# First value projection in the prologue, three weight rows per partition, and other places for the raw output weight

## The diff under test

The value projection of pair 0 moves into the prologue, and pair 0 gets a list of steps of its own, with the statistics (L) and the normalisation (A) of the next pair behind P1 and P2. The contexts and Wv are loaded first. Wk, Wv and Wq are loaded with three consecutive rows to a partition, one transfer for each matrix or group of heads, so each k or q tile is written into place by two operations (columns of heads 0 to 2, and of head 3) on ScalarE and on VectorE, and a v tile goes to every third column. The raw output weight lies over qT1, pT, oT and the beginning of dq_q, so quantised block 0 is loaded after the four stores of output weights, and the raw zero points move to the other half of dq_q.

```diff
 PRO_STEPS = """
-    i10 l a k0 i6 H2 H3 H0 H1 k1 i8 z K0 k2 y Z q0 K1 q1 K2 q2 Q0.0 v0 Q0.1 v1 Q0.2 v2 q3 S8 q4 q5 Q1.0 E8 R8
-    q6 q7 Q1.1 q8 q9 S9 q10 q11 E9 o6 o7 o8 t Q1.2 o9 o10 o11 o0 o1 o2 o3 o4 o5""".split()
+    H2 i8 v0 v1 v2 i2 H3 l V2 a V3 H0 H1 k0 k1 k2 z V0 y q0 q1 V1 Z q2 q3 K0 q4 q5 K1 q6 q7 K2 q8 Q0.0 o6 Q0.1 o7 Q0.2
+    o8 S8 o9 q9 E8 R8 o10 q10 q11 S9 o11 E9 o0 o1 o2 t o3 o4 o5 Q1.0 Q1.1 Q1.2""".split()
+FIRST_STEPS = """
+    R1
+    P0 Q2.0 S2 D0 O0 E2 R2 Q2.1
+    P1 Q2.2 S3 D1 O1 E3 Y0 R3 L
+    P2 Q3.0 Q3.1 S4 D2 O2 E4 Y1 R4 A
+    P3 Q3.2 H0 S5 D3 O3 E5 Y2 R5
...
 PAIR_STEPS = """
     V0 V1 R1 L V2 V3 A
     P0 Q2.0 S2 D0 O0 E2 R2 Q2.1
...
-WARM_UP = 14
+WARM_UP = 8
...
+        def heads_cols(wT, part, group, t):
+            at = group * QT * P
+            return wT[:, part, :, at:at + QT * P].rearrange("p c (b n) -> p c b n", b=QT)[:, :, :, t * TAIL:(t + 1) * TAIL]
+        def tail_cols(wT, part, group, t):
+            at = group * QT * P + t * P + HD
+            return wT[:, part, :, at:at + TAIL]
+        def v_cols(part, t):
+            return wvT[:, part].rearrange("p c (n t) -> p c n t", t=QT)[:, :, :, t]
...
+            sp.dma_start(xin[:, 2], ctx[0]).then_inc(ctx_first, 16)
+            sp.dma_start(wv_raw[:], Wv.rearrange("(p t) d -> p t d", t=QT)).then_inc(wv_in, 16)
+            sp.dma_start(xin[:, 3], ctx[1]).then_inc(ctx_in, 16)
             for m in range(2):
                 sp.dma_start(xin[:, m], x[m]).then_inc(x_first[m], 16)
-            load_wk(0)
...
+            sp.dma_start(wk_raw[:], Wk.rearrange("(p t) d -> p t d", t=QT)).then_inc(wk_in, 16)
...
+                rows = Wq[kv * GROUP * HD:(kv + 1) * GROUP * HD]
+                sp.dma_start(wq_raw[:, kv * QT:(kv + 1) * QT], rows.rearrange("(p t) d -> p t d", t=QT)).then_inc(wq_in[kv], 16)
+            sp.dma_start(wo_raw[:], Wo.rearrange("(b p) e -> p b e", p=P)).then_inc(wo_in, 16)
...
-            raw_block(0)
             raw_block(1)
             for kv, stored in ((2, wo_stored[0]), (3, wo_stored[1]), (0, wo_there[0]), (1, wo_there[1])):
                 store_wo(kv, stored)
+            raw_block(0)
...
-                        dst, t = {"k": wkT, "v": wvT, "q": wqT}[job[0]], int(job[1:])
-                        high(done, bank, dst[:, HIGH, :, t * P:(t + 1) * P], shape=by_chunk)
+                        high(done, bank, v_cols(HIGH, int(job[1:])), shape=by_chunk)
+                    elif job[0] in "kq":
+                        wT, (g, t) = wkT if job[0] == "k" else wqT, divmod(int(job[1:]), QT)
+                        act.wait_ge(ring_full, done)
+                        tile = by_head(ring_bank(bank))
+                        nc.scalar.activation(tail_cols(wT, HIGH, g, t), tile[:, :, QT], ACT.Copy)
+                        nc.scalar.activation(heads_cols(wT, HIGH, g, t), tile[:, :, 0:QT], ACT.Copy).then_inc(ring_high, 1)
...
                     if steps is PRO_STEPS and job[0] == "K":
-                        needs.append(f"k{job[1]}")
+                        needs.append("k2")
+                    if steps is PRO_STEPS and job[0] == "V":
+                        needs += ["v2", f"H{job[1]}"]
                     if steps is PRO_STEPS and job[0] == "Q":
-                        needs.append(f"q{int(job[1]) * QT + int(job[3])}")
+                        needs.append(f"q{int(job[1]) * QT + QT - 1}")
```

More of the change, by code:

```diff
@@ L70 @@
 PRO_STEPS = """
-    i10 l a k0 i6 H2 H3 H0 H1 k1 i8 z K0 k2 y Z q0 K1 q1 K2 q2 Q0.0 v0 Q0.1 v1 Q0.2 v2 q3 S8 q4 q5 Q1.0 E8 R8
-    q6 q7 Q1.1 q8 q9 S9 q10 q11 E9 o6 o7 o8 t Q1.2 o9 o10 o11 o0 o1 o2 o3 o4 o5""".split()
+    H2 i8 v0 v1 v2 i2 H3 l V2 a V3 H0 H1 k0 k1 k2 z V0 y q0 q1 V1 Z q2 q3 K0 q4 q5 K1 q6 q7 K2 q8 Q0.0 o6 Q0.1 o7 Q0.2
[6 more added lines that the diff above has]
+    P3 Q3.2 H0 S5 D3 O3 E5 Y2 R5
+    P4 H1 H2 S6 H3 D4 O4 E6 Y3 R6
+    P5 Q0.0 Q0.1 S7 D5 O5 E7 Y4 R7 Q0.2
+    P6 K0 K1 D6 K2 O6 P7 Y5 O7 D7 S8 Y6 Q1.0 E8 Q1.1 Y7 R8 Q1.2 S9 E9""".split()
 PAIR_STEPS = """
@@ L92 @@
 GU_EARLY = 2
-WARM_UP = 14
+WARM_UP = 8
 W_EARLY = 2
 def steps_of(i):
-    return PRO_STEPS if i < 0 else LAST_STEPS if i == PAIRS - 1 else PAIR_STEPS
+    return PRO_STEPS if i < 0 else FIRST_STEPS if i == 0 else LAST_STEPS if i == PAIRS - 1 else PAIR_STEPS
 def ring_jobs(steps):
@@ L206, in build @@
         k3T = sbuf(att, "k3T", [P, 2, 512], F32R)
-        qT = [sbuf(att, f"qT{n}", [P, 2, QT, 2 * TOK], F32R) for n in range(2)]
-        q3T = [sbuf(att, f"q3T{n}", [P, 2, 2 * TOK], F32R) for n in range(2)]
-        probs = sbuf(att, "probs", [P, 2, GROUP, 256])
+        qT, q3T = [], []
+        for n in range(2):
+            qT.append(sbuf(att, f"qT{n}", [P, 2, QT, 2 * TOK], F32R))
+            q3T.append(sbuf(att, f"q3T{n}", [P, 2, 2 * TOK], F32R))
+            if n == 0:
+                probs = sbuf(att, "probs", [P, 2, GROUP, 256])
         pT = sbuf(att, "pT", [P, 2, 2, 512], F32R)
         oT = sbuf(att, "oT", [P, 2, 2, QT, TOK], F32R)
+        dq_q = sbuf(att, "dq_q", [P, 2, NB], I32)
         v_sb = sbuf(att, "v_sb", [P, 2, 4, KV * HD], F32R)
@@ L215, in build @@
         dq_t = sbuf(att, "dq_t", [P, 2, 2 * NB])
-        dq_q = sbuf(att, "dq_q", [P, 2, NB], I32)
         gidx_f = probs[0:2 * DC + NT, 0, 0, 0:P]
@@ L229, in build @@
         with ExitStack() as before:
[L231 to L234, removed]
+            to_kT = 2 * DC * (HEADS + 2 * KV) * HD + 2 * DC * 4 * P + 4 * D
+            sbuf(before, "room_before_kT", [P, to_kT])
+            wk_raw = sbuf(before, "wk_raw", [P, QT, D])
+            wv_raw = sbuf(before, "wv_raw", [P, QT, D])
+            to_qT1 = 2 * 512 + 2 * (QT + 1) * 2 * TOK + 2 * GROUP * 256
+            sbuf(before, "room_before_qT1", [P, to_qT1])
             wo_raw = sbuf(before, "wo_raw", [P, DC, HEADS * HD])
+            to_woT = 2 * (QT + 1) * 2 * TOK + 4 * 512 + 4 * QT * TOK + 2 * NB + 8 * KV * HD
+            sbuf(before, "room_before_woT", [P, to_woT - DC * HEADS * HD])
             wq_raw = sbuf(before, "wq_raw", [P, KV * QT, D])
-            wv_raw = sbuf(before, "wv_raw", [P, QT, D])
-            wk_raw = sbuf(before, "wk_raw", [P, QT, D])
         with ExitStack() as early:
@@ L271, in build @@
         wv_in, wo_in = sem("wv_in"), sem("wo_in")
-        wk_in = [sem(f"wk_in{j}") for j in range(QT)]
+        wk_in = sem("wk_in")
         wq_in = [sem(f"wq_in{kv}") for kv in range(KV)]
@@ L331, in x2T_cols, with by_head @@
             return x2T[m // 4][:, part, :, m % 4 * P:(m % 4 + 1) * P]
+        def by_head(bank):
+            return bank.rearrange("p (c b i) -> p c b i", c=DC, b=GROUP)
+        def heads_cols(wT, part, group, t):
[6 more added lines that the diff above has]
+            return wvT[:, part].rearrange("p c (n t) -> p c n t", t=QT)[:, :, :, t]
         def in_rows(src, i):
@@ L339, in _ @@
         def _(sp):
-            def load_wk(j):
-                sp.dma_start(wk_raw[0:HD, j], Wk[j * HD:(j + 1) * HD]).then_inc(wk_in[j], 16)
-                sp.dma_start(wk_raw[HD:P, j], Wk[QT * HD + j * TAIL:QT * HD + (j + 1) * TAIL]).then_inc(wk_in[j], 16)
+            sp.dma_start(xin[:, 2], ctx[0]).then_inc(ctx_first, 16)
+            sp.dma_start(wv_raw[:], Wv.rearrange("(p t) d -> p t d", t=QT)).then_inc(wv_in, 16)
+            sp.dma_start(xin[:, 3], ctx[1]).then_inc(ctx_in, 16)
             for m in range(2):
                 sp.dma_start(xin[:, m], x[m]).then_inc(x_first[m], 16)
-            load_wk(0)
[L347 to L350, removed]
+            sp.dma_start(wk_raw[:], Wk.rearrange("(p t) d -> p t d", t=QT)).then_inc(wk_in, 16)
             sp.wait_ge(gi_chain, 1)
@@ L359, in _ @@
             for m, name in enumerate(("gate", "up")):
-                sp.dma_start(dq_q[m * ZROWS:(m + 1) * ZROWS, 0, 0:NB // PACK],
+                sp.dma_start(dq_q[m * ZROWS:(m + 1) * ZROWS, 1, 0:NB // PACK],
                              quant[name][2].rearrange("g (b n) -> (g b) n", b=ZB)).then_inc(zraw_in, 16)
-            sp.dma_start(dq_q[2 * ZROWS:2 * ZROWS + DOWN_GROUPS, 0, 0:D // PACK], down[2]).then_inc(zraw_in, 16)
+            sp.dma_start(dq_q[2 * ZROWS:2 * ZROWS + DOWN_GROUPS, 1, 0:D // PACK], down[2]).then_inc(zraw_in, 16)
             for kv in range(KV):
[L364 to L368, removed]
+                rows = Wq[kv * GROUP * HD:(kv + 1) * GROUP * HD]
+                sp.dma_start(wq_raw[:, kv * QT:(kv + 1) * QT], rows.rearrange("(p t) d -> p t d", t=QT)).then_inc(wq_in[kv], 16)
+            sp.dma_start(wo_raw[:], Wo.rearrange("(b p) e -> p b e", p=P)).then_inc(wo_in, 16)
             for m, name in enumerate(("gate", "up")):
@@ L371, in _ @@
             sp.dma_start(table_d[:, 0, :], down[1]).then_inc(table_out, 16)
-            sp.dma_start(wo_raw[:], Wo.rearrange("(b p) e -> p b e", p=P)).then_inc(wo_in, 16)
             sp.dma_start(gates[:, 0:1], bass.AP(g_xattn.tensor, 0, [[0, P], [1, 1]])).then_inc(gates_in, 16)
@@ L653, in evacuate @@
```

(25 more changed lines are left out.)

## The computation

```python
def xattn(latents, context, Wq, Wk, Wv, Wo):
    hidden = concatenate([context, latents], axis=1)
    q = (latents @ Wq.T)            # 16 heads x 96
    k = (hidden @ Wk.T)             # 4 heads x 96
    v = (hidden @ Wv.T)
    attn = softmax(q @ k.T / sqrt(96))     # 4 query heads to one k/v head
    return (attn @ v) @ Wo.T
x = x + tanh(g_xattn) * xattn(layernorm(x), ctx, Wq, Wk, Wv, Wo)
x = x + tanh(g_ffn) * ffn(layernorm(x), gate, up, down)   # (silu(h @ Wg) * (h @ Wu)) @ Wd, weights dequantised
```

## Baseline

| what | value |
|---|---|
| time, median of 3 runs | 556.8 us (555.94 to 556.93) |
| profiled execution: its own time / its span | 556.05 us / 554.2 us |
| TensorE matmul busy | 539.1 us (97%) |
| VectorE busy | 357.7 us (65%) |
| ScalarE busy | 265.4 us (48%) |
| GpSimd busy | 136.9 us (25%) |
| mean granted TensorE clock | 0.997 |

### Its profile

How to read it: one execution, slowest core, us unless ns; L and a number is a source line. 1 busy time by engine, 2 the same in 40 slices (tenths; PEclk the granted TensorE clock), 3 DMA queues, 4 the chain that set the end, 5 groups by cost and what they waited for, 6 DMA issues and landing times.

```text
span 554.2 us, 8459 instructions
## 1 busy us (share of the span) xinstructions
PE 539.1 (97%) x3111; PEld 469.3 (85%) x3111; DVE 357.7 (65%) x701; ACT 265.4 (48%) x712; POOL 136.9 (25%) x199
## 2 busy tenths in 40 slices
PE   8988999999999999999999999999999999999997
PEld 7887988888988888988888988888888878888885
DVE  5875799977799976789966699768443423110112
ACT  3565377653477653477653486566243221111110
POOL 1010365542365542354531352310000000000000
PEclk9999999999999999999999999999999999999999
DMA  8986737876767876766653893531743102100001
GB/s 232 271 318 281 277 128 235 286 241 194 260 210 241 273 243 179 245 177 224 216 164 116 292 302 100 155 102 58 228 114 105 33 1 86 67 0 1 0 1 76
DMA packets 42454, 93.30 MB, mean 168 GB/s; under 512 B 4840, under 2 KB 15098, under 8 KB 41902
## 3 DMA queue, kind: packets, MB, share of 16 engines
q1 hardware_dynamic: 32510, 53.83, 30.1%
q10 hardware_dynamic: 6048, 22.02, 13.2%
q0 software_dynamic: 3856, 16.91, 9.2%
HBM read 73.75 MB, written 19.07 MB: 167 GB/s over the span
## 4 chain that ended last, share of the span: by engine, by line
PE 81%; DVE 10%; ACT 6%; DMA 2%; issue 1%; SPq 0%; ACTq 0%; DVEq 0%
PE ps_ring L1072 20%; PE ps_ring L1043 12%; PE ps_scores L1043 10%; PE ps_ring L1180 9%; PE ps_ring L1167 7%; PE ps_scores L1147 7%; PE ps_pt L1220 5%; PE ps_ring L1220 5%; PE ps_pt L1155 3%; ACT probs L663 2%; DVE pT L957 1%; PE ps_ring L1126 1%; DMA wo_scratch<-woT 1%; DMA xin<-in_ctx_dram 1%; ACT oT L652 1%; DVE negmax L907 1%
## 5 line engine op out<-in xcount | busy, mean ns | idle before, releaser
L533 POOL TENSOR_SCALAR probs<-probs,rsums 128x256 f32<-128x256 f32 x128 | 61.2, 493 | 97.9 <-DVE rsums L912 64.5
L1072 PE MATMUL ps_ring<-hT,wqT 128*128 128x256 f32 x576 | 76.9, 286 | 0.1
L1072 PEld LDWEIGHTS ps_ring<-hT,wqT 128*128 128x128 f32 x576 | 72.2, 191 | 1.9 <-DVE kT L768 0.6
L1180 PE MATMUL ps_ring<-woT,oT 128*128 128x512 f32 x288 | 71.4, 392 | 0.0
L1043 PE MATMUL ps_ring<-x2T,wgu 128*128 128x512 f32 (+1 forms) x288 | 68.0, 390 | 0.1
L554 POOL TENSOR_TENSOR dq_q<-dq_q,dq_t 128x688 f32<-128x688 f32 (+2 forms) x27 | 40.9, 1513 | 103.3 <-DVE dq_q L829 103.3
L1180 PEld LDWEIGHTS ps_ring<-woT,oT 128*128 128x128 f32 x288 | 53.4, 188 | 11.8
L1043 PEld LDWEIGHTS ps_ring<-x2T,wgu 128*128 128x128 f32 (+1 forms) x288 | 53.1, 186 | 11.9 <-DVE x2T L835 0.2
L663 ACT ACTIVATE probs<-ps_scores,negmax 128x256 f32<-128x256 f32 x128 | 58.3, 468 | 6.6 <-DVE negmax L907 6.4
L1043 PE MATMUL ps_scores<-x2T,wgu 128*128 128x512 f32 (+1 forms) x240 | 56.4, 390 | 0.0
L1167 PE MATMUL ps_ring<-pT,v_sb 128*96 128x512 f32 x192 | 50.3, 397 | 4.5 <-DVE pT L957 4.5
(11 more groups left out here) (117 smaller groups left out, 924.9 us busy)
## 6 DMA issues: line engine op xcount, KB each, us to landing
woT<-wo_scratch ACTq DMA_DIRECT2D x42, 512.0 KB, 4.6
wo_scratch<-woT SPq DMA_DIRECT2D x4, 1536.0 KB, 6.3
wgu_scratch<-dq_q SPq DMA_DIRECT2D x16, 344.0 KB, 4.4
st_gu<-wgu_scratch SPq DMA_DIRECT2D x20, 256.0 KB, 4.3
wo_raw<-in_L_xattn_Wo_dram SPq DMA_DIRECT2D x1, 3072.0 KB, 18.9
dq_q<-_L_ffn_gate_qweight_dram SPq DMA_DIRECT2D x8, 344.0 KB, 5.9
dq_q<-in_L_ffn_up_qweight_dram SPq DMA_DIRECT2D x8, 344.0 KB, 4.9
dq_q<-_L_ffn_down_qweight_dram SPq DMA_DIRECT2D x10, 256.0 KB, 3.5
```

The lines of the kernel that those rows point to most:

```text
L533: op = nc.gpsimd.tensor_scalar(probs[:, u % 2, h], probs[:, u % 2, h], rsums[:, u % 2, h:h + 1], 1.0, ALU.mult, ALU.mult)
L1072: op = nc.tensor.matmul(dst, stationary(a, c), moving(b, c), start=(c == 0 and n == 0), stop=(c == DC - 1 and n == len(PASSES) - 1))
L1180: op = nc.tensor.matmul(bank, oT[:, u % 2, pa, j], woT[u // 2 % 2][:, j, pb], start=(j == 0 and n == 0), stop=(j == QT - 1 and n == len(PA ...
```

## Expected

TensorE sets the end once attention begins, VectorE close behind, so gains come from the prologue: 5.6 us, less about 1 us for split tiles and 1 to 1.5 us for layer norm, net about 3.3 us: 553.5 us, within 550.3 to 557.2.

## Timing with the edit

New time over old: 1.007, so slower.

| | before | after |
|---|---|---|
| time, median of 5 runs | 556.27 us (555.42 to 556.93) | 560.88 us (558.47 to 560.98) |
| ratio after to before | | 1.007, 95% interval 1.0047 to 1.0093 |
| profiled execution: its own time / its span | 556.05 / 554.2 us | 558.47 / 556.7 us |
| TensorE matmul busy | 539.1 us | 537.5 us |
| VectorE busy | 357.7 us | 359.0 us |

The changed kernel is slower, by 4.6 us in the medians. Its runs lie at two levels: two at 558.5 us with a mean granted clock of 1.000, and three at 560.9 us with 0.997 or 0.998. The profiled execution is one of the first kind, so 2.4 us of the growth are in it, and the rest has to be looked for in a profile of the second kind (first experiment).

What follows compares the result with a forecast made beforehand.

Steps and rivals of the forecast that it cites:

- the prologue: Stretch before attention: earlier start, no store wait and better clock were to gain 5.6 us, less about 1 us for split tiles.
- the next pair's layer norm: In pair 0, where VectorE is nearly full: its statistics, 1.25 us, no longer hide beside value products, costing 1 to 1.5 us.
- the tiles written by two operations: In the prologue: two operations per engine for each k and q tile add VectorE work and small TensorE gaps, about 1 us.
- the half-clock stretch behind the old 2.27 us wait: In the prologue, behind TensorE's store wait: clock averaging 0.83 over 10 us, counted as a 1.7 us gain.
- strongest way to a slower time: First quantised block loads behind the last two weight stores, arriving 5 us late on VectorE: about 559 us; slower with 0.15.
- run under the query tiles: In the prologue: the two output-weight stores were to run while query tiles are computed, removing TensorE's wait, 2.3 us.
- the wait that would go: In the prologue: TensorE's 2.27 us standstill for the store of a split output weight, counted as a 2.3 us gain.
- The start: First real product at about 8.5 us instead of 11.09 us: 2.6 us gained, less 1 us for transposes now behind it.

Runs made afterwards that it cites:

- first experiment: The changed kernel run again with no edit, beside the kernel before: 559.17 us (558.56 to 560.95), ratio 1.0053; its profiled execution took 560.95 us.

## Review

### Why the change made the kernel slower, and where the prediction went wrong

Forecast was a gain of 3.3 us, from the 556.8 us then measured to 553.5 us; measured was a loss of 4.6 us, from 556.3 to 560.9 us. In the profiled executions at 556.05 and 558.47 us the loss is 2.4 us: the prologue gave 1.43 us, the next pair's layer norm cost 2.36 us and the first quantised block 0.88 us (both measured in variants, one by one), and the way from the first pair's fifth unit to the end 0.6 us. The sum of the prediction had a gain of 4.6 us for the first, after taking off 1 us for the tiles written by two operations, a loss of 1 to 1.5 us for the second, and nothing for the other two. So two of its terms failed in size, the prologue's by 3.2 us and the layer norm's by about 1 us, and the block was left out of the sum.

**The main cause of the slower time is the next pair's layer norm on VectorE.** In the kernel before, the first pair of batch rows began with about 9 us of value products on TensorE, under which VectorE, with time to spare, computed the layer norm of the second pair. With the products in the prologue, the layer norm stood among the units of the first pair, where VectorE is busy for 19.34 of 20 us, and TensorE waited 1.71 us for the normalised rows. With this work alone moved into idle VectorE time of the prologue, the way from the first pair's first unit to its fifth took 31.58 instead of 33.94 us, and the kernel 556.46 us, where the changed kernel beside it took 559.17 us and the kernel before 556.26 us: 2.7 us, nearly as much as the loss of 2.9 us. The prediction named this step and took "1 to 1.5 us" for it. It measured 2.36 us on the way to the fifth unit.

**The clock gave nothing that can be relied on.** The prediction counted 1.7 us as a gain, since the half-clock stretch behind the old 2.27 us wait would go. It went. But in a profiled execution of the changed kernel at 560.95 us, the granted clock fell to half (1.2 instead of 2.4 GHz) for 3.4 us behind the new 1.71 us wait, and the way to the fifth unit took 1.58 us more than in the one at 558.47 us, where the clock did not fall. The other 0.9 us between these two was there when the first pair began. Nor does a fixed price show in the runs: two of the changed kernel with a mean clock of 0.996 took 558.56 and 559.07 us and one with 1.000 took 559.17 us, and among 20 runs of the kernel before, the only one with 1.000 took 557.25 us, the longest time of all. The Trainium skill (TensorE: Matmul & The Clock Gate, section HAM oscillation — how this bites in real kernels) tells of TensorE that is throttled again after it has waited for data and goes on at half rate. The trace at 560.95 us agrees, with 1.71 us of waiting, shorter than the waits of the page's example, and a clock of 0.5 behind it; the trace at 558.47 us has the same wait and a clock of 1.00 behind it.

**The first quantised block: right in kind, other in detail.** The prediction's strongest way to a slower time was a raw block of quantised weights that arrives late and holds up VectorE ahead of the attention output. It did, for 0.74 us, and then for another 0.98 us for the gathered scales, which the prediction had not seen: their row numbers were computed at the very end of the prologue, which no longer had 9 us behind it. In a variant with both operands ready, the way to the fifth unit was 0.88 us shorter, though the kernel took 562.89 us, as a weight store in its prologue took 9.19 us instead of 5.32 us. 2.36 and 0.88 us together are 3.24 us, and the first pair had grown by 3.23 us; that the fit is so close is partly luck, as each figure comes from single executions that began the first pair at other times. With the value products back at the head of the first pair, the same way took 30.73 us, as before the change (30.71 us). The Trainium skill (DVE: scalar operands, raw-bit mode, write accounting and state across instructions, section 5, Flops that outlive an instruction) says that VectorE's queue is one in-order queue. The trace agrees: the attention output's subtraction started at 70.47 us, 0.1 us behind the block's last operation, although its product had left TensorE at about 67.2 us.

**The prologue gave 1.4 us, not 4.6 us.** The prediction let the two weight stores "run under the query tiles" and took 2.3 us for the wait that would go. The first store did run there, issued at 42.84 us, and no tile waited for it. The second was issued only at 52.15 us, behind the last of its tiles, and TensorE waited 1.15 us for the tiles behind it; ahead of that it waited 1.5 us for tiles that ScalarE took up only after exponentials, which ended at about 53.4 us. The two are together more than the 2.27 us of before. With the tiles reordered so that the second store is issued at 47.79 us, the first pair began 1 to 2 us earlier and the kernel took 557.32 us, against the same 559.17 us. The start was mis-sized too: the first product came at 9.84 us, not 8.5 us, since TensorE waits 1.9 us for the value weights' split, and a tile written to every third column takes VectorE 831 instead of 677 ns. A k or q tile takes it 543 + 278 ns instead of 678 ns.

**With the layer norm moved and the store earlier** the kernel took 555.0 us beside 556.0 us of before, at a ratio of 0.9991 (0.9979 to 1.0004). So even with both repairs a gain isn't shown, though one of 1 us is within the interval. TensorE's wait behind the first block is still in it and has grown from 1.34 to 1.9 us: the first pair begins 1.8 us earlier (60.05 against 61.84 us), but the gathered scales land only 1.2 us earlier (68.2 against 69.5 us).

Left open: 0.6 us that the changed kernel loses slowly behind the first pair's fifth unit, where 460.2 us to the end became 460.8 or 460.9 us in every variant. The output projections' matmuls are the visible difference, first before and then after:

```profile
L1180 PE MATMUL ps_ring<-woT,oT 128*128 128x512 f32 x288 | 71.4, 392 | 0.0
```

```profile
L1218 PE MATMUL ps_ring<-woT,oT 128*128 128x512 f32 x288 | 72.4, 395 | 0.0
```

Each takes 3 ns more. The buffers that they read lie at other addresses than before, but whether that is the reason wasn't tried.

### What to carry to other kernels

Before moving a block of work of the bottleneck engine, list what the other engines do under it, and give each of these a new place: here the layer norm on VectorE and the waits for the first quantised block, 2.4 and 0.9 us on the way to the fifth unit, had been free only because 9 us of products ran above them. Where two engines are both nearly full, work added to the second one is paid for by the first: here about 3.1 us of layer norm cost 2.4 us, and if it makes TensorE wait, perhaps a half-clock stretch besides. And read for each wait that a move is to remove which instruction issues the transfer: if that instruction stays where it is, so may the wait.

### What the runs showed of the hardware

The half-clock stretches followed waits of very different lengths, and not in every execution. Behind TensorE's 1.71 us wait in the first pair the clock fell for 3.41 us in one profiled execution of the changed kernel and not in another. Behind a wait of 1.9 us at 53 to 55 us it fell in the kernel with the second store earlier (mean 0.66 over 55 to 60 us), and behind one of 1.87 us at nearly the same place, in the kernel that also had the layer norm moved, it did not. In waits of 5.0 us (the operands of the first block earlier) and 5.8 us (the value products back in the first pair) it fell before TensorE went on, and stayed at half for 6.83 and 13.65 us; the second of these stretches holds another wait of 1.66 us.

With three rows of a weight to one partition, in one transfer, Wv's 768 KB landed 4.6 us after its issue instead of 7.2 us, and between 10 and 20 us the queues moved 418 GB/s instead of 268 GB/s, at a DMA share of 1.02 and 1.05. How much of this the longer rows make isn't shown: Wv was also issued second instead of behind the first query rows, and other transfers were under way beside it.
